# A graph network's two convolutions: x + b2 stored by the first, loaded by the second

## The edit

Before, both convolutions loaded `x` and both had bias products. Now VectorE also adds `b2` to the loaded rows of `x` in the first convolution, into a buffer `XB` that lies over the staging area of the weights, and SyncE's queue stores them to a tensor `biased` in memory. The second convolution loads `biased` in the place of `x`, and its `dense` has no bias product: the first of the 12 products starts the sum. A few semaphores of the set-up were merged.

```diff
+    xb_dram = nc.dram_tensor("biased", [N, D], fp32).ap()
...
+        XB = stage[0:R].rearrange("p (s k d) -> p s k d", s=2, k=TN)
+        b2_row = sb("b2_row", [R, D])
...
             def load_x(g, s, first):
                 if not first:
                     sp.wait_ge(a["xn"], g - 1)
+                    sp.wait_ge(a["xb"], g - 1)
                 load_rows(sp, X[0:R, s], rows_of(x, g), a[f"x{s}"])
...
+            def store_xb(g, s):
+                sp.wait_ge(a["xb"], g + 1)
+                store_rows(sp, rows_of(xb_dram, g), XB[:, s], a[f"sx{s}"])
...
             with sp.Fori(1, NG // 4 - 1) as i:
                 for n in range(4):
                     load_x(4 * i + n + 2, n % 2, False)
+                    store_xb(4 * i + n, n % 2)
                     store_h(4 * i + n - 3, (n + 1) % 2)
                     load_records(4 * i + n + 4, n)
...
             def load_xb(g, s, first):
...
-                load_rows(sp, X[0:R, s], rows_of(x, g), b[f"x{s}"])
+                load_rows(sp, X[0:R, s], rows_of(xb_dram, g), b[f"x{s}"])
...
+            def biased_a(g, s, turn, first):
+                if not first:
+                    dve.wait_ge(a[f"sx{s}"], 32 * turn)
+                for k in range(TN):
+                    last = v.tensor_tensor(XB[:, s, k, :], X[0:R, s, k, :], b2_row[:, :], ALU.add)
+                last.then_inc(a["xb"], 1)
+
             def turn_a(g, s, turn, first=False):
 
                 edge_ends(g + 1, 1 - s, a, first)
                 rstd_a(g + 1, 1 - s)
-                low_parts(g, s, a, range(2 * KD))
+                low_parts(g, s, a, range(KD))
+                biased_a(g + 1, 1 - s, turn + s, g < 1)
+                low_parts(g, s, a, range(KD, 2 * KD))
                 stats_a(g + 2, s, turn + 1)
...
             def dense(s, bias, wl, wr_, done):
                 for k in range(TN):
                     o = banks[4 + 2 * s + k // 2][0:R, (k % 2) * D:(k % 2) * D + D]
-                    t.matmul(o, ones_r[:, 0:R], bias_r[:, bias, :], start=True, stop=False)
+                    if bias is not None:
+                        t.matmul(o, ones_r[:, 0:R], bias_r[:, bias, :], start=True, stop=False)
...
-                dense(s, 1, "w2l", "w2r", b["D"])
+                dense(s, None, "w2l", "w2r", b["D"])
```

More of the change, by code:

```diff
@@ L78, in gnn_ffn_kernel @@
         f2_hi, f2_lo = sb("f2_hi", [P, KH, D], f32r), sb("f2_lo", [P, KH, D], f32r)
[L79 to L82, removed]
+        bias_in = sb("bias_in", [2, 2, D])
+        bias_h = sb("bias_h", [2, 2, D])
+        bias_hi = sb("bias_hi", [2, 2, D], f32r)
+        bias_r = sb("bias_r", [P, 2, D], f32r)
         fb1_col = sb("fb1_col", [P, KH])
@@ L151, in gnn_ffn_kernel @@
         banks = [ctx.enter_context(nc.psum_tensor(f"ps_{i}", [P, 512], fp32)) for i in range(8)]
-        q = sems("q_", "dst_in src_in near_in pool_step pool_const bias_ld w_ld w_hi w_lo ends dram_out ends_in carries "
-                       "rest_set rest_out fix_ok fix_ga place listed carry_ld blk_last_ok blk_all blk_idx row_in lo_done lo_in rec_done rec_out dve_step near_set waited")
-        a = sems("a_", "x0 x1 rec0 rec1 rec2 rec3 st0 st1 ga0 ga1 idx stats aggr sqrt rstd nmr nme xn gn S T A D hi lo h")
+        q = sems("q_", "dst_in src_in near_in pool_const bias_ld w_ld w_hi w_lo ends dram_out ends_in carries "
+                       "rest_out fix_ok fix_ga place listed carry_ld blk_last_ok blk_all blk_idx row_in lo_in tables rec_out dve_step cleared waited")
+        a = sems("a_", "xb sx0 sx1 x0 x1 rec0 rec1 rec2 rec3 st0 st1 ga0 ga1 idx stats aggr sqrt rstd nmr nme xn gn S T A D hi lo h")
         fix_names = "done free rec idx in step aggr sqrt op sums rows row_step row_aggr row_sqrt row_in T lo D res st landed"
@@ L195, in _ @@
             sp.dma_start(src_i, src_blk).then_inc(q["src_in"], 16)
-            sp.wait_ge(q["near_set"], 1)
+            sp.wait_ge(q["cleared"], 2)
             sp.dma_start(near_i[1:R, 0:1], dst_blk[0:R - 1, EB - 1:EB]).then_inc(q["near_in"], 16)
@@ L208, in _ @@
             sp.dma_start(carry_in[:, :], carry_dram.rearrange("c p -> p c")).then_inc(q["carry_ld"], 16)
-            sp.wait_ge(q["rec_done"], 1)
+            sp.wait_ge(q["tables"], 1)
             sp.dma_start(rec[0:E, :].rearrange("(p j) w -> p j w", p=R), stat[:, :, :]).then_inc(q["rec_out"], 16)
             sp.dma_start(rec[E:E + EC, :], pad_rec[:, :]).then_inc(q["rec_out"], 16)
-            sp.wait_ge(q["rest_set"], 1)
+            sp.wait_ge(q["cleared"], 1)
             sp.dma_start(rest_dram.rearrange("(p a) w -> p (a w)", p=R),
                          no_row[:, 0:2 * (REST_OCTS + 1) * OCT]).then_inc(q["rest_out"], 16)
-            sp.wait_ge(q["lo_done"], 1)
+            sp.wait_ge(q["tables"], 2)
             sp.dma_start(lo_dram.rearrange("(p k) -> p k", k=TN), lo_i[:, :]).then_inc(q["dram_out"], 16)
@@ L248, in _ @@
                 load_x(g + 2, g % 2, False)
+                store_xb(g, g % 2)
                 if g >= 3:
@@ L259, in _ @@
                     load_x(g + 2, g % 2, False)
+                if g < NG:
+                    store_xb(g, g % 2)
                 store_h(g - 3, (g - 3) % 2)
@@ L262, in _ @@
                 sp.wait_ge(a[f"st{s}"], 32 * (NG // 2))
+                sp.wait_ge(a[f"sx{s}"], 32 * (NG // 2))
             def repair(f, second):
@@ L273, in repair @@
                         before = sp.value_load(fix_before[0:1, ds(g, 1)], min_val=0, max_val=NG * CH_MAX)
-                        sp.dma_start(X[0:R, 0], rows_of(x, g)).then_inc(f["rows"], 16)
+                        sp.dma_start(X[0:R, 0], rows_of(xb_dram if second else x, g)).then_inc(f["rows"], 16)
                         sp.dma_start(XN[0:R, 0], rows_of(h_dram if second else x, g)).then_inc(f["rows"], 16)
@@ L353, in _ @@
             gp.memset(ident[:, :], 0.0)
-            gp.memset(tri[:, :], 1.0).then_inc(q["pool_step"], 1)
-            pool.wait_ge(q["pool_step"], 1)
+            gp.memset(tri[:, :], 1.0).then_inc(q["pool_const"], 1)
+            pool.wait_ge(q["pool_const"], 1)
             gp.affine_select(out=ident[:, :], in_=ident[:, :], compare_op=ALU.not_equal, fill=1.0, base=0,
@@ L367, in _ @@
             iota(lane[:, 1:2], [[0, 1]], NC, NC).then_inc(q["pool_const"], 1)
-            for n, t in enumerate((b1, b2, fb2)):
+            for n, t in enumerate((b1, fb2)):
                 gp.dma_start(bias_in[:, n, :], t.rearrange("(a d) -> a d", a=1).broadcast_to([2, D])).then_inc(q["bias_ld"], 16)
+            gp.dma_start(b2_row[:, :], b2.rearrange("(a d) -> a d", a=1).broadcast_to([R, D])).then_inc(q["bias_ld"], 16)
             gp.dma_start(fb1_col[:, :], fb1.rearrange("(h p) -> p h", p=P)).then_inc(q["bias_ld"], 16)
@@ L532, in _ @@
                 v.memset(wg[k].bitcast(i32), N)
-            after(v.memset(no_row, N), q["rest_set"])
-            after(v.memset(near_i[:, :], -1), q["near_set"])
+            after(v.memset(no_row, N), q["cleared"])
+            after(v.memset(near_i[:, :], -1), q["cleared"])
             v.memset(pad_rec[:, 1:2], -FAR)
@@ L557, in _ @@
             after(v.tensor_copy(run_end[:, 2:3], to_end[:, 0:1]), q["ends"])
-            dve.wait_ge(q["pool_const"], 1)
+            dve.wait_ge(q["pool_const"], 2)
             dve.wait_ge(q["blk_all"], 1)
@@ L576, in _ @@
             v.tensor_copy(ones_r[:, :], ones[:, :])
-            v.tensor_scalar(bias_r[:, :, :].rearrange("p n d -> p (n d)"), iota_n[:, 0:1].broadcast_to([P, 3 * D]), 0.0, None, ALU.mult)
+            v.tensor_scalar(bias_r[:, :, :].rearrange("p n d -> p (n d)"), iota_n[:, 0:1].broadcast_to([P, 2 * D]), 0.0, None, ALU.mult)
             after(v.tensor_copy(bias_hi[:, :, :], bias_in[:, :, :]), st)
@@ L594, in _ @@
             dve.wait_ge(q["src_in"], 16)
-            after(v.tensor_copy(stat[:, :, 0].bitcast(i32), src_i), q["rec_done"])
+            after(v.tensor_copy(stat[:, :, 0].bitcast(i32), src_i), q["tables"])
             dve.wait_ge(q["row_in"], 16 * TN)
@@ L602, in _ @@
             after(v.scalar_tensor_tensor(lo_f[:, :], blk_f[:, :], float(EB), blk_cnt[:, :], ALU.mult, ALU.add), st)
-            after(v.tensor_copy(lo_i[:, :], lo_f[:, :]), q["lo_done"])
+            after(v.tensor_copy(lo_i[:, :], lo_f[:, :]), q["tables"])
             weight_low(len(convs))
@@ L699, in _ @@
             stats_a(1, 1, 0)
+            dve.wait_ge(q["bias_ld"], 16 * 6)
+            biased_a(0, 0, 0, True)
             turn_a(0, 0, 0, True)
@@ L707, in _ @@
             edge_ends(NG - 1, 1, a, False)
+            biased_a(NG - 1, 1, NG // 2 - 1, False)
             low_parts(NG - 2, 0, a, range(KD, 2 * KD))
@@ L873, in turn_b @@
                     router_b(g - 2, s, not last)
+            for s in range(2):
+                dve.wait_ge(a[f"sx{s}"], 32 * (NG // 2))
             repair(fa, False)
@@ L1245, in _ @@
             pe.wait_ge(q["blk_last_ok"], 1)
-            pe.wait_ge(q["pool_const"], 1)
+            pe.wait_ge(q["pool_const"], 2)
```

(14 more changed lines are left out.)

## The computation

```python
def sage_conv(x, src, tgt, W_l, b, W_r):
    agg = mean_aggregate(x, src, tgt, x.shape[0])     # mean of x[src] over the edges of each tgt
    return agg @ W_l + b + x @ W_r

h = relu(sage_conv(layernorm(x), src, dst, W1_l, b1, W1_r))
x = x + sage_conv(h, src, dst, W2_l, b2, W2_r)        # b2 is added to every row, and so is x
...                                                   # then a feed-forward part on half of the rows
```

## Baseline

| | value |
|---|---|
| time, median of 3 runs | 3401.03 us (3400.32 to 3401.62) |
| time of the profiled execution | 3401.07 us |
| its span | 3399.3 us |
| TensorE busy | 3120.1 us, 92% |
| VectorE busy | 2451.0 us, 72% |
| GpSimd busy | 2068.1 us, 61% |
| ScalarE busy | 1722.5 us, 51% |
| read from and written to memory | 317.76 MB and 130.78 MB |

### Its profile

How to read it: one execution, slowest core, us unless ns; L and a number is a source line. 1 busy time by engine, 2 the same in 40 slices (tenths; PEclk the granted TensorE clock), 3 DMA queues, 4 the chain that set the end, 5 groups by cost and what they waited for, 6 DMA issues and landing times.

```text
span 3399.3 us, 79121 instructions
## 1 busy us (share of the span) xinstructions
PE 3120.1 (92%) x24170; PEld 3007.2 (88%) x24171; DVE 2451.0 (72%) x7768; ACT 1722.5 (51%) x3532; POOL 2068.1 (61%) x2361
## 2 busy tenths in 40 slices
PE   0999999999989999999999916799999999999998
PEld 0999999999989999999999915688888888888887
DVE  5788878888757999999999975455656555565654
ACT  2888888888865666666666601122222222222222
POOL 3556556556536666565665407776766767676776
PEclk9999999999999999999999957899999999999999
DMA  4666666666658888888888801211121111111111
GB/s 105 169 179 181 188 183 184 180 186 180 186 147 209 238 238 234 234 240 239 238 235 234 217 23 19 33 40 46 38 48 38 45 41 43 43 40 47 37 40 22
DMA packets 471191, 447.33 MB, mean 132 GB/s; under 512 B 171805, under 2 KB 426277, under 8 KB 471153
## 3 DMA queue, kind: packets, MB, share of 16 engines
q1 hardware_dynamic: 342721, 259.26, 27.2%
q0 software_dynamic: 126032, 184.50, 22.2%
q10 hardware_dynamic: 2400, 3.15, 0.3%
HBM read 317.76 MB, written 130.78 MB: 132 GB/s over the span
## 4 chain that ended last, share of the span: by engine, by line
PE 62%; POOL 12%; issue 12%; DMA 8%; DVE 5%; POOLq 0%; ACT 0%; DVEq 0%; SPq 0%; ACTq 0%
PE ps L1271 13%; PE ps L1259 13%; PE ps L1258 13%; PE ps L1257 13%; PE ps L1264 7%; POOL sb_X L382 6%; DMA sb_X<-result,sb_ig 6%; POOL sb_SG L382 4%; PE ps L1278 3%; DVE sb_XN L1001 2%; POOL rest_rows L468 1%; DVE sb_G L1025 1%; DVE sb_G L923 1%; POOL sb_pool_scrap L348 0%; PE ps L1376 0%
## 5 line engine op out<-in xcount | busy, mean ns | idle before, releaser
L382 POOL DMA_INDIRECT sb_GB<-hidden,sb_idx x500 | 517.6, 1035 | 176.2 <-issue 176.2
L382 POOL DMA_INDIRECT sb_G<-in_x,sb_idx x500 | 514.7, 1029 | 176.4 <-issue 176.1
L650 DVE TENSOR_TENSOR sb_U<-ps,sb_U 128x500 fp32r<-128x500 f32 x800 | 501.6, 670 | 158.7 <-ACT sb_U L1080 157.0
L1080 ACT ACTIVATE sb_U<-ps 128x500 fp32r<-128x500 f32 x800 | 436.5, 587 | 269.5 <-PE ps L1271 195.8
L1271 PE MATMUL ps<-sb_S,sb_GB 128*128 128x100 f32 x4000 | 481.2, 276 | 27.2 <-ACT sb_GB L1099 19.6
L1230 ACT ACTIVATE sb_GL<-ps,sb_fb_col 128x500 f32<-128x500 f32 x416 | 282.4, 679 | 441.1 <-PE ps L1411 430.6
L1271 PEld LDWEIGHTS ps<-sb_S,sb_GB 128*128 128x128 f32 x4000 | 468.7, 194 | 28.5 <-issue 17.6
L1257 PE MATMUL ps<-sb_f_hi,sb_U 128*125 128x256 f32 x1664 | 470.7, 283 | 3.6 <-DVE sb_U L1017 3.6
L1259 PE MATMUL ps<-sb_f_hi,sb_U 128*125 128x256 f32 x1664 | 470.2, 283 | 0.0
L1258 PE MATMUL ps<-sb_f_lo,sb_U 128*125 128x256 f32 x1664 | 468.9, 282 | 0.0
L1223 ACT ACTIVATE sb_CTH<-ps 128x500 fp32r<-128x500 f32 x106 | 56.9, 586 | 640.7 <-PE ps L1264 640.7
(11 more groups left out here) (272 smaller groups left out, 8948.9 us busy)
## 6 DMA issues: line engine op xcount, KB each, us to landing
sb_X<-in_x SPq DMA_DIRECT2D x200, 448.0 KB
hidden<-sb_O SPq DMA_DIRECT2D x100, 448.0 KB
sb_XN<-hidden SPq DMA_DIRECT2D x100, 448.0 KB
result<-sb_O SPq DMA_DIRECT2D x100, 448.0 KB
sb_X<-in_x SPq DMA_DIRECT2D x200, 52.0 KB
sb_edge_tab<-edge_records SPq DMA_DIRECT2D x500, 2.0 KB
sb_G<-in_x,sb_idx POOLq DMA_INDIRECT x500
sb_GB<-hidden,sb_idx POOLq DMA_INDIRECT x500
```

Of the source, the lines that this page charges most:

```text
L382: gp.indirect_dma_start(out=out_t[:, j], out_offset=None, in_=table, in_offset=bass.IndirectOffsetOnAxis(ap=offsets[:, j:j + 1], axis=0), ...
L650: v.tensor_tensor(lo[:, s, d, :], banks[bank][:, 0:GN], hi[:, s, d, :].bitcast(fp32), ALU.subtract).then_inc(e["lo"], 1)
L1080: s_.activation((XTH if own else ATH)[:, s, d, :], banks[bank][:, 0:GN], ACT.Copy).then_inc(e["hi"], 1)
```

## Expected

TensorE was taken to bound both convolutions, VectorE close below in the second. 3401 - 38 (bias products) + 10 (later gathers) + 1 (where stages meet) = 3374 us, 8 times in 10 between 3350 and 3408 us.

## On the chip

The kernel now needs 2.2% more time.

The changed kernel takes 3476.15 us, as a median of 4 runs (3472.22 to 3477.13), against 3400.68 us before in the same comparison: ratio 1.022, 95% interval 1.0207 to 1.0233. It is 75.5 us slower. The profiled execution has a span of 3470.5 us.

What follows compares the result with a forecast made beforehand.

Steps and rivals of the forecast that it cites:

- The gain in the second convolution: Second convolution: four bias products fewer take 0.45 us off TensorE; 0.38 us saved per group counted, 38 us in all.
- VectorE's additions: First convolution: four additions of 125x256 cost VectorE 1.4 us per group and should fill its waits for gathered rows.
- The store: First convolution: storing x + b2 lifts the DMA share from 0.65 to about 0.87, where TensorE still ran without idling.
- gathers that land later: First convolution: allowance for gathered rows delayed by the fuller DMA, 0.1 us per group, 10 us.
- The way to the other side: First convolution: late gathers make the gather-to-normalization loop outlast TensorE's two groups, 70 us, 3433 us; slower by over 0.2%: 0.14.

## Afterwards

### Why the prediction was wrong

**The outcome and its main cause.** The change is 75.5 us slower because the store of `x + b2` made SyncE's serial stream longer than TensorE's turn. SyncE issues the row transfers of the first convolution one after the other, reads five start indices per group and issues five record loads. Before the change that already filled the 9.23 us per group that TensorE needed; with the store it took 10.5 us, and SyncE took TensorE's place as the limit. With only the read of the start indices and its register work taken out of that queue (the records then come from fixed rows), and every store, byte and addition of the change kept, the kernel took 3350.2 us, against 3476 for the changed kernel and 3398.5 for the one before. That is the number that shows it.

**The gain in the second convolution: right, a little small.** The prediction took four bias products off a TensorE that is full, 0.45 us, and counted 0.38 of it because VectorE was close at 8.47 us. The convolution went from 9.23 to 8.73 us per group with TensorE still full. With the bias products alone taken out the kernel took 3347.6 us against 3396.0, 48 us less, where 38 had been counted. VectorE at 581 of 600 us busy held nothing back.

**VectorE's additions: right.** The estimate was 1.4 us per group, 81.1 / 57 = 1.4 was measured, and the claim was that they would fit into its waits. With the additions kept and the stores left out the kernel took 3347.4 us, the same as with no additions.

**The store: the step that failed.** The prediction argued that the store "adds as many bytes as the second convolution's extra load", that TensorE ran without idling at such a share, and allowed "0.1 us per group, 10 us, for gathers that land later". That a fuller DMA leaves TensorE full is true: with the index read taken out the first convolution ran so at a share of 0.79 (0.87 had been counted). But the sum priced the store by its bytes at the gathers alone. It cost time in SyncE's stream, and SyncE was in no term of the sum. The measured term is 124 us in place of 10. The second convolution was a poor witness, as SyncE reads no indices and loads no records there.

**The way to the other side: right direction, wrong cause.** It was priced at 3433 us, 70 us for gathers that land late, against 3476 and 124 measured. What came late in the changed kernel were the loads of `x` (107.4 us of VectorE's waits in 57 groups, none for gathers), and they were late because they were issued late. With the stores cut to 8 KB per group but still issued by SyncE the kernel took 3444.4 us, 97 us more than without them. In no run did VectorE wait longer for gathered rows than before the change, 47.7 us in 600; with the stores issued by ScalarE it was 26.7 and 29.1 us.

**Where it could have been read.** The busy shares in the profile are those of the engines that compute; for SyncE's queue its waits and its timeline tell how full it is. In the first convolution before the change SyncE waited 2.5 us in 60 groups. Four row transfers about 0.53 us apart (2.1 us), an index read of 2.6 us, 1.5 us of register work, five record issues over 2.7 us and 0.2 to 0.7 us until the next load make about 9.2 us. Two more issues at 0.5 us each give 10.2, over TensorE's 9.23: 100 us in 100 groups, before any slowing by the transfers.

**What stays open.** SyncE's turn grew by 10.5 - 9.2 = 1.3 us, while the two issues take about 1.03 us (816.45 to 817.48 in the trace). Beside them the two stores of `hidden` grew from medians of 0.34 and 0.35 us to 0.93 and 0.47, and the index read shrank from 2.6 to 2.1. So part of the read's length gives way, and how much room SyncE really had before isn't known. Two stores of 8 KB together cost 97 us with issues alone; full stores issued by ScalarE, after the normalizations, still cost 108 us of the 124 with none of SyncE's issues, and there the index read was longer than before the change, 3.1 us. Each way alone gives most of the loss, so the 124 us don't divide into the two. That transfers in flight, or the other engine's issues, hold up SyncE's read and stores fits these figures; no run separated it.

### What to carry to other kernels

A queue that issues transfers is an engine with a turn of its own: before adding a transfer to a loop, add up the issues, register reads and register work of that queue per turn, or look at how little it waits in a stretch where its loop still runs, and hold that against the turn of the engine that paces. If it is full, take serial work out of it; here a register read and its register work, taken out, gave back what the store had cost. Moving issues to another engine is no sure way out: here it gained nothing at one place in ScalarE's stream and some 17 us at another, with SyncE as full as before.

### What the runs showed of the hardware

- Moving the issues did not free the queue. Two stores per group moved from SyncE to ScalarE left SyncE full at 10.3 to 10.5 us per group. The Trainium skill's page "DMA: Bandwidth & Descriptors", section "Issuing engines are not separate DMA queues", says that issuing from several engines saves only sequencer time, "which is usually small relative to the DMA itself". The runs agree: no more than that was gained, and one issue, 0.34 us, is small beside the 3.7 us until the rows of `x` landed in one group. Yet eleven issues, a register read and register work in a row were the limit of this loop.
- A register read of five numbers is anything but fixed in time: 0.69 to 3.3 us in the changed kernel, up to 5.8 us with ScalarE issuing the stores. The same page, section "Latency and other measured facts", gives a floor of about 600 ns for a `tensor_load`, which agrees with the shortest, while the medians here are 2.1 to 3.1 us.
- A store of one partition took 0.67 us to issue, one of 112 partitions 0.34 us.
